# A chunked recurrence on TensorE: where the half-height state products stand in the stream

### What does this kernel compute?

```python
def step(S, inp):
    r_t, dec_t, k_t, v_t, kk_t, a_t = inp
    b_t = kk_t * a_t
    sa = jnp.einsum('bvk,bk->bv', S, -kk_t)
    S = S * dec_t[:, None, :] + sa[:, :, None] * b_t[:, None, :] + v_t[:, :, None] * k_t[:, None, :]
    o_t = jnp.einsum('bvk,bk->bv', S, r_t)
    return (S, o_t)
S0 = jnp.zeros((b, d, d), x.dtype)
_, o = jax.lax.scan(step, S0, (tm(r), tm(decay), tm(k), tm(v), tm(kk), tm(a)))
```

### What was edited?

TensorE alone is touched, in the recurrence. `keyed` moves from behind `hidden` to directly behind `products`, and its two half-height products with the state now come ahead of its two full-height ones. `out`, which was made for one tile before `inner(4)` and for the other after it, is split otherwise: `out_values` makes the full-height product with `V` for both tiles ahead of `inner(4)`, and `out` makes the product with `U` for both tiles and then the half-height one for both, after it. The number and the shapes of the matmuls stay the same.

```diff
             def keyed(i, p):
-                pe.wait_ge(s_maskk, 2 * i + 2)
-                pe.wait_ge(s_V, i + 1)
                 wait(pe, s_O, i)
-                for t in range(2):
-                    pe.matmul(pN[:, t, :], PM[:, p, t, 256:384], V[:, p, t, :], start=True, stop=False)
                 pe.wait_ge(s_Z, i + 1)
                 for t in range(2):
                     h = slice(t * D, t * D + D)
-                    m = pe.matmul(pN[:, t, :], FT[h, p, Q * 128:Q * 128 + 128], flat(Z[h, p]), start=False, stop=True)
+                    pe.matmul(pN[:, t, :], FT[h, p, Q * 128:Q * 128 + 128], flat(Z[h, p]), start=True, stop=False)
+                pe.wait_ge(s_maskk, 2 * i + 2)
+                pe.wait_ge(s_V, i + 1)
+                for t in range(2):
+                    m = pe.matmul(pN[:, t, :], PM[:, p, t, 256:384], V[:, p, t, :], start=False, stop=True)
                 m.then_inc(s_pN, 1)
...
-            def out(i, p, t):
-                if t == 0:
-                    pe.wait_ge(s_Z, i + 2)
-                h = slice(t * D, t * D + D)
-                pe.matmul(pO[:, t, :], PM[:, p, t, 384:512], V[:, p, t, :], start=True, stop=False)
-                pe.matmul(pO[:, t, :], PM[:, p, t, 128:256], U[:, t, :], start=False, stop=False)
-                m = pe.matmul(pO[:, t, :], FT[h, p, R * 128:R * 128 + 128], flat(Z[h, p]), start=False, stop=True)
-                if t == 1:
-                    m.then_inc(s_pO, 1)
+            def out_values(i, p):
+                pe.wait_ge(s_Z, i + 2)
+                for t in range(2):
+                    pe.matmul(pO[:, t, :], PM[:, p, t, 384:512], V[:, p, t, :], start=True, stop=False)
+
+            def out(i, p):
+                for t in range(2):
+                    pe.matmul(pO[:, t, :], PM[:, p, t, 128:256], U[:, t, :], start=False, stop=False)
+                for t in range(2):
+                    h = slice(t * D, t * D + D)
+                    m = pe.matmul(pO[:, t, :], FT[h, p, R * 128:R * 128 + 128], flat(Z[h, p]), start=False, stop=True)
+                m.then_inc(s_pO, 1)
...
                 if inv: products(i, p)
+                if state: keyed(*s)
                 if front: hidden(*f)
-                if state: keyed(*s)
...
-                if state: out(*s, 0)
+                if state: out_values(*s)
                 if inv: inner(i, p, 4)
-                if state: out(*s, 1)
+                if state: out(*s)
                 if inv: merge(i, p, 4)
```

### What did one profiled run look like?

One profiled execution on the slowest core, in us unless ns is written; L12 is line 12 of the kernel. 1 busy time (PEld: TensorE's weight loads), 2 busy tenths in 40 slices (PEclk: granted clock), 3 DMA queues, 4 the chain that ended last, 5 costly groups with the idle time before them and its releaser, 6 DMA issues. The chain is left out here.

```text
span 4247.5 us, 74998 instructions
## 1 busy us (share of the span) xinstructions
PE 3856.6 (91%) x22716; PEld 2497.3 (59%) x22716; DVE 3074.7 (72%) x5474; ACT 2793.3 (66%) x5888; POOL 397.8 (9%) x516
## 2 busy tenths in 40 slices
PE   7996599999997699899999999999999999998465
PEld 4554488888886577655555555555555555555455
DVE  2222566666566667689989989998998999898645
ACT  2232645555553466588888888888888888886132
POOL 0000111111111000000000000000000000000757
PEclk9887699999997599999999999999999999998577
DMA  6331100000001200020000000000000000000232
GB/s 72 39 39 27 24 1 0 0 0 0 0 0 30 62 13 1 8 84 4 5 0 5 9 0 4 5 5 0 4 5 0 4 4 5 0 0 14 71 81 65
DMA packets 207459, 73.41 MB, mean 17 GB/s; under 512 B 191201, under 2 KB 199905, under 8 KB 207361
## 3 DMA queue, kind: packets, MB, share of 16 engines
q1 hardware_dynamic: 200128, 61.20, 7.7%
q0 software_dynamic: 7232, 10.95, 0.8%
HBM read 36.42 MB, written 29.33 MB: 15 GB/s over the span
## 5 line engine op out<-in xcount | busy, mean ns | idle before, releaser
L2039 DVE TENSOR_TENSOR D_El<-D_E,D_Eh 128x896 f16<-128x896 f32 x1372 | 1498.3, 1092 | 216.3 <-ACT D_E L2024 192.7
L2024 ACT ACTIVATE D_E<-D_pS 128x896 f32<-128x896 f32 x1372 | 1241.3, 916 | 0.1
L2023 ACT ACTIVATE D_Eh<-D_pS 128x896 f16<-128x896 f32 x686 | 629.0, 917 | 212.6 <-PE D_pO L2001 207.9
L1983 PE MATMUL D_pS<-D_qhi,Fhl 128*128 128x448 f16 x2744 | 744.3, 353 | 5.3 <-DMA D_qlo<-Fhl 5.3
L2001 PE MATMUL D_pO<-D_Eh,ftok 128*128 128x448 f16 x2744 | 743.2, 352 | 1.4 <-DVE D_El L2039 1.4
L1983 PE MATMUL D_pS<-D_qlo,Fhl 128*128 128x448 f16 x2744 | 744.1, 353 | 0.0
L2001 PE MATMUL D_pO<-D_El,ftok 128*128 128x448 f16 x2744 | 743.1, 352 | 0.0
L2037 DVE CAST D_Eh<-D_E 128x896 f16<-128x896 f32 x686 | 425.3, 620 | 0.0
L1983 PEld LDWEIGHTS D_pS<-D_qhi,Fhl 128*128 (+1 forms) x2744 | 268.6, 98 | 256.6 <-DMA D_qlo<-Fhl 5.6
L2001 PEld LDWEIGHTS D_pO<-D_Eh,ftok 128*128 (+1 forms) x2744 | 266.3, 98 | 258.4 <-DVE D_El L2039 8.3
L1983 PEld LDWEIGHTS D_pS<-D_qlo,Fhl 128*128 (+1 forms) x2744 | 268.8, 98 | 251.3 <-issue 1.3
(11 more groups left out here) (338 smaller groups left out, 5015.5 us busy)
## 6 DMA issues: line engine op xcount, KB each, us to landing
expert_rows<-D_zeros SPq DMA_DIRECT2D x32, 265.4 KB
A_xa<-in_x SPq DMA_DIRECT2D x8, 784.0 KB, 14.3
A_xb<-in_x SPq DMA_DIRECT2D x8, 784.0 KB, 14.1
E_rest<-expert_rows SPq DMA_DIRECT2D x24, 146.0 KB
h_tokens<-A_hst SPq DMA_DIRECT2D x28, 112.0 KB
B_hin<-h_tokens SPq DMA_DIRECT2D x28, 112.0 KB, 2.7
O_hin<-h_tokens SPq DMA_DIRECT2D x28, 112.0 KB, 2.6
h_rwkv<-O_ho SPq DMA_DIRECT2D x28, 112.0 KB, 2.5
```

The source lines that it names most:

```text
L1983: m = pe.matmul(pS[:, r % 3, half, 0:QH], keys, q[:, b % 2, half * QH:half * QH + QH], start=(q is qhi), stop=(q is qlo))
L2023: act.activation(Eh[:, r % 3], pS[:, r % 3, :, 0:QH], ACT.Exp, scale=1.0 / (FS * FS))
L2024: act.activation(E[:, r % 3], pS[:, r % 3, :, 0:QH], ACT.Exp, scale=1.0 / (FS * FS), accum_out=den[:, bass.ds(b * U + n, 1)]).then_inc(s_E, 1)
L2039: dve.tensor_tensor(El[:, r % 3], E[:, r % 3], Eh[:, r % 3], ALU.subtract).then_inc(s_lo, 1)
```

### How fast was the old version?

| what | value |
|---|---|
| time, median of 3 runs | 4249.15 us (4221.9 to 4261.51) |
| the profiled execution's own time | 4249.32 us |
| its span | 4247.5 us |
| mean granted TensorE clock | 0.928 |
| PE busy over the span | 3856.6 us (91%) |
| recurrence in the trace | about 540 to 1338 us |
| 700 to 1200 us: PE / DVE / ACT / POOL busy | 485.13 / 302.48 / 251.62 / 81.67 us |
| 700 to 1200 us: granted clock | 1.00 |

### What was predicted before the run?

The prediction took TensorE's nearly gapless stream to bound the recurrence. `out` saves 0.5 us, `keyed`'s move costs 0.2: 0.3 us a pass, 15 us over 49 passes, giving 4,233 us, range 4,208 to 4,256.

### Did it help?

New time over old: 0.9958, so close to no change.

| | before | after |
|---|---|---|
| median of 20 runs each | 4242.38 us (4221.9 to 4266.44) | 4230.36 us (4206.74 to 4243.3) |
| ratio, with its 95% interval | | 0.9958 [0.9938, 0.9978] |
| the profiled execution's own time | 4249.32 us | 4216.7 us |
| its span | 4247.5 us | 4214.9 us |
| one pass of the recurrence, mean of 48 | 16.41 us | 15.85 us |

A forecast was written before the change was run, and what follows sets the result against it.

The forecast's parts named there:

- What bounds the recurrence: Recurrence: TensorE issues nearly without a gap, 485.13 of 500 us busy; a shorter stream shortens the 16.48 us pass if other engines keep up.
- The saving in `out`: `out` in the recurrence: both tiles made together cost 1.4 us instead of 1.9, saving 0.5 us a pass.
- The move of `keyed`: Recurrence: `keyed` next to `products` saves 0.3 us of stream, but ScalarE's late level-1 copy starts the merge 0.2 us later.
- The sum: Recurrence: 0.5 - 0.2 = 0.3 us saved a pass, 15 us over 49 passes.
- The rest: Kernel outside the recurrence, over 3,400 us: stays as it was.
- The way to the slower side: Recurrence: ScalarE's delay passes through level-1 and level-2 copies, eating 0.9 us a pass instead of 0.2; kernel about 4,270 us.

### Why was the prediction right, and which of its terms was off?

The main cause of the measured outcome: TensorE sets the pace of the recurrence, and the change takes one of two stretches of half-height products (those over the 64 channels, on half of TensorE's rows) out of `out` and lets the products of the two tiles run at once. That is 0.6 us in every one of 49 passes. From one `products` to the next, a pass took 16.48 us before and 15.90 with the whole change. With only `out` changed it took 15.89, with only `keyed` moved 16.49, and with the whole change but `out`'s products made one tile after the other 16.49.

**What bounds the recurrence.** The prediction took TensorE's instruction stream, 97% busy at a granted clock of 1.00, as the bound, and the wait of VectorE's scaling for `out` as the link to the next pass. That holds: with only `out` changed, 0.61 us less in the stream made the pass 0.59 us shorter, and with the whole change the scaling's longest wait for `out` fell from 2.2 to 1.6 us.

**The saving in `out`, put at 0.5 us.** It was 0.61 us (2.46 to 1.85 us over the stretch from `out`'s first product to the merge behind it). The mechanism was right. What the sum left out is the 0.1 us by which a stretch of half height also lengthens the full-height group behind it: `inner(4)` took 0.55 us while it stood behind one, and 0.45 without.

**The move of `keyed`, put at 0.3 us of stream saved and a merge 0.2 us later, since ScalarE's copy would come late.** The merge is that of the inverse's first level; it needs ScalarE's copy of the product of `inner(1)`, and that copy stands behind the three activations of `hidden`. That the stream's saving would be eaten by ScalarE was right: with only `keyed` moved the kernel stayed where it was, ratio 1.0007 [0.9978, 1.0036], a pass of 16.49 against 16.48 us, and in every second pass the merge held TensorE idle for 0.18 us until the copy came. The size was off, and this is the term that missed most, by 0.2 us against 0.1 in `out`: with the whole change the merge began 4.11 and 4.03 us into two passes in a row where it had begun at 4.06, so the move cost about nothing instead of 0.2 us. The prediction moved the copy's old start by the whole delay of `hidden`, to 4.0 us into the pass; it began at 3.83 (1110.29 - 1106.46). Before, it stood 0.43 us behind the start of the activation ahead of it (1203.46 - 1203.03), and after, 0.28 us (1110.29 - 1110.01): it had been waiting for TensorE's product a little, and that slack took up part of the delay. Before, the copy began 0.53 us behind the start of `inner(1)`, and it begins 0.53 us behind it (1002.97 - 1002.44) where both copies stand ahead of `hidden`'s activations and it waits for nothing but that product. A wait found in the old schedule must be taken off before a delay is added to it.

The prediction's other half of this term, 0.3 us of stream saved, left out VectorE. Up to `inner(1)` the groups themselves do cost 0.3 us less, but `inner(1)` begins only 0.21 us earlier in the pass (2.57 against 2.78), since its weight load now waits 0.3 us for VectorE's `R_XX`, which is ready 2.5 us into the pass in both kernels. The wait costs the group of `hidden` ahead 0.08 us (1109.03 - 1108.52 against 1201.97 - 1201.54). It costs `inner(1)` itself about 0.1 us more, as an estimate: it takes 0.64 us and took 0.65 before, though it no longer stands behind a stretch of half height, which made `inner(4)` 0.1 us longer. No run took this wait away.

**The sum.** 0.5 - 0.2 = 0.3 us a pass and 15 us were forecast; the traces show 0.58 us and 28 us. The time of 4230.36 us lies near the 4233 forecast, but in part by luck. The forecast started from 4249.15, the median of three runs, and twenty runs give 4242.38. And the runs of the whole kernel show less than the recurrence does: the ratio gives 18 us (9 to 26), the medians differ by 12. So the time that was named came closer than the reasoning did. The rest was called unchanged, and in the mean it may be; from run to run it is not. From the last product of `out` to the first product of the attention took 466.8 us before and 466.7 after, but 452.6, 463.9, 484.0 and 484.0 us in the profiled executions with only `keyed` moved, only `out` changed, the level-1 copy moved ahead and `out` one tile after the other. The code there is the same in all. The mean granted clock in the 300 us behind the recurrence was 0.79, 0.76, 0.69 and 0.69 in these four, and 0.74 before and after. That is up to 31 us of scatter, more than the effect, and why the pass and not the kernel's time is what tells the experiments apart.

**The way to the slower side**, in which ScalarE's delay is passed on and eats 0.9 us a pass, did not come. The delay ended at the first merge. But its cause was real: with both of ScalarE's copies put ahead of `hidden`'s activations, on top of the whole change, the pass fell by another 0.21 us to 15.69. With the level-1 copy alone put ahead it stayed at 15.92, since TensorE then waited for the other one.

### What carries over to other kernels?

Count the stretches of half-height matmuls in a stream that TensorE bounds, not only the matmuls: put those of both halves next to each other, and count the groups on both sides of a stretch in the sum. When a reorder takes time out of one engine's stream, look at what the engines behind it do first with what now comes later: a copy that stood behind a long activation in program order takes the gain back, and moving one such copy may only show the next. Look also at what feeds the group that now comes earlier: here VectorE's `R_XX` let it come 0.21 us earlier and no more.

### What did the runs show of the hardware?

A stretch of half height costs about 0.4 us, at the full granted clock and with fp32 operands: 0.1 us in the full-height group ahead of it, 0.2 us in the stretch itself, and 0.1 us in the full-height group behind it. The 0.2 us fall half on its first group and half on its last, as the stretch of three groups at the start of a pass shows. There the last one (L489) takes 0.32 us (1107.22 to 1107.54) and the like one in the middle 0.22. The first (L454), of 256 columns, takes 0.54, and twice 0.22 would be 0.44. In the kernel after the change, four half-height instructions with half-height ones on both sides take 0.22 us (L458, 1107.00 to 1107.22), half of the 0.44 us that four full-height ones of the same 128 columns take (L519). So one stretch fewer (0.4 us) and four instructions that share the time of two (0.2 us) give the 0.6 us that `out` saved.

The Trainium skill, page "TensorEngine Tiling (Array Packing)", section "Tiling Modes", says that a change of the tiling mode drains TensorE, and a change of the tile within a mode does not, and that tiles work independently. The traces agree with both: the middle group of a stretch bears none of the 0.4 us, and its four instructions, two on the upper and two on the lower half, run in half the time. Height isn't the only such change here: a full-height pair also takes 0.32 us instead of 0.22 (1204.98 to 1205.30, before) ahead of a group with 64 stationary columns (L508).

Part of a stretch's cost thus stands in the rows of the full-height groups on both sides. Splitting one stretch of four instructions into two of two cost 0.61 us: 0.4 us for the stretch more and 0.2 us for the lost overlap of the halves.
